# The own tile as PSUM seed and a VectorE add in the last layers, and the weighted layer in the same fused form

**Trace summary.** The page is one execution under the profiler, slowest core; times in us unless marked ns, Lnnn a source line. Parts: engine busy times, 40 slices in busy tenths (PEclk is TensorE's granted clock), DMA queues, the critical chain, the costliest instruction groups (busy, mean ns, idle before and its releaser), DMA issues. The chain is left out here.

```text
span 8722.9 us, 182638 instructions
## 1 busy us (share of the span) xinstructions
PE 5490.9 (63%) x31584; PEld 4343.1 (50%) x31585; DVE 5111.2 (59%) x18982; ACT 3242.2 (37%) x9436; POOL 5255.7 (60%) x5651
## 2 busy tenths in 40 slices
PE   5777721568656768888665764665333477677576
PEld 2333311458555655555555663530333466666566
DVE  7777765684468763334577985889888322122122
ACT  2555525006300872222111660024555334245145
POOL 3777725762575347777676337733666675575673
PEclk9888865779777998898777996889555699899799
DMA  0000026558555983333477994579444345355376
GB/s 13 1 1 1 1 76 208 141 158 260 162 147 151 332 268 92 93 91 93 108 156 163 290 274 119 157 202 253 133 133 132 92 132 146 88 138 150 104 196 184
DMA packets 1729197, 1230.46 MB, mean 141 GB/s; under 512 B 182370, under 2 KB 1603237, under 8 KB 1729079
## 3 DMA queue, kind: packets, MB, share of 16 engines
q1 hardware_dynamic: 1293878, 660.84, 26.4%
q0 software_dynamic: 208832, 464.95, 20.6%
q10 hardware_dynamic: 226368, 103.52, 4.1%
HBM read 686.74 MB, written 542.49 MB: 141 GB/s over the span
## 5 line engine op out<-in xcount | busy, mean ns | idle before, releaser
L1029 PE MATMUL ps<-ring,hot 128*128 x6272 | 1252.1, 370 | 1143.9 <-POOLq L949 732.0
L1029 PEld LDWEIGHTS ps<-ring,hot 128*128 128x128 f32 x6272 | 1115.8, 266 | 1280.5 <-issue 1276.1
L1207 POOL DMA_INDIRECT ring<-table,staged x1176 | 1168.6, 994 | 514.4 <-issue 305.3
L1010 DVE SCALAR_TENSOR_TENSOR acc<-acc,keep_now,ps 128x128 f32<-128x128 f32 (+1 forms) x3136 | 1075.4, 343 | 573.8 <-PE ps L1029 556.2
L1260 PE MATMUL ps<-own,ident 128*128 x4704 | 1015.3, 300 | 590.3 <-DVE hot L1234 527.2
L969 POOL DMA_INDIRECT ring<-table,staged x1176 | 1127.9, 959 | 396.2 <-issue 293.3
L1234 DVE TENSOR_TENSOR hot<-iota,rel_dst 128x512 f32<-128x512 f32 x588 | 391.7, 691 | 1450.8 <-ACT ps L1276 590.2
L1260 PEld LDWEIGHTS ps<-own,ident 128*128 128x128 f32 x4704 | 781.3, 209 | 652.8 <-issue 651.7
L1262 PE MATMUL ps<-ring,hot 128*128 x4704 | 973.9, 291 | 0.0
L1262 PEld LDWEIGHTS ps<-ring,hot 128*128 128x128 f32 x4704 | 780.0, 208 | 0.0
L1478 POOL DMA_DIRECT2D table<-out x294 | 220.9, 751 | 877.3 <-ACT out L1738 321.6
(11 more groups left out here) (388 smaller groups left out, 13226.3 us busy)
## 6 DMA issues: line engine op xcount, KB each, us to landing
own<-table SPq DMA_DIRECT2D x392, 256.0 KB
agg<-acc SPq DMA_DIRECT2D x1176, 64.0 KB
agg<-acc ACTq DMA_DIRECT2D x1176, 64.0 KB
h<-table SPq DMA_DIRECT2D x294, 256.0 KB
agg<-agg SPq DMA_DIRECT2D x294, 256.0 KB
table<-out POOLq DMA_DIRECT2D x294, 256.0 KB
x<-x SPq DMA_DIRECT2D x196, 256.0 KB
residual<-y POOLq DMA_DIRECT2D x196, 256.0 KB
```

The lines of the kernel that those rows point to most:

```text
L1010: dve.scalar_tensor_tensor(acc[:, q, 0:cols], acc[:, (q - 1) % SPT, 0:cols], keep[:, q:q + 1], k.ps[:, q % 8, 0:cols], ALU.mult, ALU.add). ...
L1029: pe.matmul(k.ps[:, q, 0:cols], hot[:, q, :], ring[:, bass.ds(places[q], cols)], start=True, stop=True).then_inc(s.step_done.sem, 1)
L1207: pool.indirect_dma_start(ring[:, q * D:(q + 1) * D], None, table, bass.IndirectOffsetOnAxis(ap=staged[:, b, q:q + 1], axis=0)).then_inc(k ...
```

**Old kernel.**

| | us |
|---|---|
| median of 3 runs (8718.45 to 8732.42) | 8726.83 |
| the profiled execution, own time | 8724.57 |
| its span | 8722.9 |

**Task.**

```python
# third layer: a graph convolution with edge weights
ew = concat([edge_weight, ones(n)])            # every node has a loop of weight 1
deg = segment_sum(ew, col); dinv = rsqrt(deg)
out = segment_sum((x @ W)[row] * (dinv[row] * ew * dinv[col])[:, None], col) + b
out = elu(out)                                 # then a batch norm over the nodes and a layer norm
# fourth layer: three convolutions without weights, a loop at every node
for l in range(3):
    h = x @ W[l]
    x = segment_sum(h[src] * (dinv[src] * dinv[dst])[:, None], dst) + b[l]
```

**Modification.**

1. `graph_pass` seeds PSUM with the own tile itself: one ACT copy of 4x128 columns per group (L1318 of the changed kernel) in place of four scaled instructions. PE's product with the identity goes, with its buffer and its zeros; a step is one product (L1301). PE loads 16 register values per eight steps, DVE 5 (4 before).
2. Row or residual are now added after `end`. An `addend` buffer holds them: in the first two passes ACT fills it (L1309, four instructions per group, after `begin`), in the last SP loads the residual into it. DVE adds `total = sums + addend` (L1274, 512 columns) after every half's one-hots; where no group is due, the register points at a spare block, so that the add is done on zeros: 196 adds a pass, 96 of them real, and two more behind the loop (L1278). SP's store waits for DVE's add (by a count that it loads, L1366) and no longer for `end`.
3. The weighted layer's summation becomes a `graph_pass(weighted=True)` without addend: four one-hots per half, each with its weight (L1259), then `end` scales by the node's factor and SP stores the finished rows.
4. `elu_pass` loads one array in place of two; the add and the scaled add become one add of the bias (L1886, 512 columns).
5. `plan_steps` works out the new tables once; the table of square roots of degrees goes.

```diff
-def graph_pass(k, table, out, out_scale, row=None, tiles=None):
+def graph_pass(k, table, out, out_scale, row=None, tiles=None, weighted=False):
...
-                        dve.tensor_tensor(hot[:, q:q + HALF, :], k.iota[:, :].unsqueeze(1).to_broadcast([P, HALF, P]),
-                                          k.rel[o][:, bass.ds(step + q, HALF)].unsqueeze(2).to_broadcast([P, HALF, P]),
-                                          ALU.is_equal).then_inc(s.onehot_ready.sem, 1)
+                        if weighted:
+                            for n in range(HALF):
+                                ins = dve.tensor_scalar(hot[:, q + n, :], k.iota[:, :],
+                                                        k.rel[o][:, bass.ds(step + (q + n), 1)],
+                                                        k.weight[:, bass.ds(step + (q + n), 1)],
+                                                        ALU.is_equal, ALU.mult)
+                        else:
...
+                        ins.then_inc(s.onehot_ready.sem, 1)
+                        if not adds_to:
+                            continue
+
+                        at = bass.ds(need[3 + half], BLOCK)
+                        dve.wait_ge(added.sem, adds + (region * 2 + half))
+                        dve.tensor_tensor(total[:, at], sums[:, at], addend[:, at], ALU.add).then_inc(added.sem, 1)
...
-                        pe.matmul(to, k.ident[:, :], own[:, bass.ds(owns[q], D)], start=False, stop=True,
-                                  skip_group_check=True)
...
+            def constants(lap, n):
+                for q in range(GT):
+                    ins = act.activation(block_of(addend, n % RING)[:, q, :], row[:, :], ACT.Copy,
+                                         scale=k.dinv_c[:, bass.ds((lap * UNROLL + n) * GT + q, 1)])
...
+                act.copy(k.ps[:, first:first + GT, 0:D], seed[:, r]).then_inc(seeded.sem, 1)
...
+            def turn(lap, n, more):
+                end(lap, n)
+                if more > 1:
+                    begin(lap, n + 2)
+                if more and row is not None:
+
+                    constants(lap, n + 1)
...
+                    turns = sp.value_load(k.ctl_added[0:1, bass.ds(lap * UNROLL + n, 1)], min_val=1, max_val=STEPS)
+                    sp.wait_ge(added.sem, added.at(turns))
...
+            def biased(t):
+                dve.wait_ge(k.sp_dma[t.r].sem, t.landed(1))
+                dve.tensor_tensor(tb[:, t.r], ab[:, t.r], k.b["gcn"][:, :, :], ALU.add).then_inc(s.x_ready.sem, 1)
...
-            lambda: sum_over_nodes(k, "dst", t1, D, k.agg, weighted=True),
-            lambda: elu_pass(k, t1, k.elu_out),
+            lambda: graph_pass(k, t1, t0, k.dinv_w, weighted=True),
+            lambda: elu_pass(k, t0, k.elu_out),
```

More of the change, by code:

```diff
@@ new lines, in _ @@
+                    c.wait()
+                    for part in range(2):
+                        dve.tensor_scalar(k.ctl_need[:, :, 3 + part], slot[:, part::2], float(RING), float(GT * D),
+                                          ALU.add, ALU.mult)
+                    c.mark(dve.tensor_scalar(full_row[:, 0, 0:GROUPS - 2], k.ctl_last[:, 1:GROUPS - 1], 2, None,
+                                             ALU.arith_shift_right))
+                    c.wait()
+                    dve.tensor_scalar(k.ctl_added[:, 0:GROUPS - 2], full_row[:, 0, 0:GROUPS - 2], 1.0, None, ALU.add)
@@ L872, in _ @@
+                    for part in range(2):
+                        dve.memset(k.ctl_added[:, GROUPS - 2 + part:GROUPS - 1 + part], halves + 1 + part)
                 dve.wait_ge(last_in, 16)
@@ L1159, in graph_pass @@
     LEAD = 5
+    BLOCK = GT * D
     laps = GROUPS // UNROLL
     loads = 1 if tiles is None else 2
-    seeded, finished = s.part_ready, s.out_ready
+    seeded, finished, added = s.part_ready, s.out_ready, s.second_add
+    adds_to = row is not None or tiles is not None
     top = s.step_done.base
@@ L1215, in _ @@
         def _(dve):
-            dve.memset(own[:, SLOTS * D:], 0.0).then_inc(zeroed, 1)
+            c = Chain(k.dve_chain, dve)
+            for buf in (sums, addend) if adds_to else ():
+                c.mark(dve.memset(buf[:, RING * BLOCK:], 0.0))
+            c.wait()
+            k.dve_chain.advance(c.n)
             with dve.Fori(0, STEPS // HOTS) as it:
@@ L1220, in _ @@
                 step = dve.snap(it * HOTS)
+                adds = dve.snap(it * (HOTS // HALF) + added.base)
                 for region in range(2):
@@ L1223, in _ @@
                         k.ctl_need[0:1, bass.ds(it * 2 + region, 1), :].rearrange("a m c -> a (m c)"),
-                        engines=[dve.engine], min_val=0, max_val=STEPS,
-                        skip_runtime_bounds_check_because="worked out by plan_steps, and masked below")[1]
+                        engines=[dve.engine], min_val=0, max_val=RING * BLOCK,
+                        skip_runtime_bounds_check_because="worked out by plan_steps, waits are masked below")[1]
                     dve.wait_ge(s.tiles_ready.sem, s.tiles_ready.at(need[0] & 1023))
@@ L1253, in _ @@
                         skip_runtime_bounds_check_because="worked out by plan_steps")[1]
-                    slots, banks, owns = (places[n * REGION:(n + 1) * REGION] for n in range(3))
+                    slots, banks = places[:REGION], places[REGION:]
                     for q in range(REGION):
```

130 lines of the change are left out of this document (63 added, 67 removed).

**Estimate beforehand.** No engine bounds the whole; gathers pace graph passes early, a four-engine loop late. Graph passes 160 us less, weighted sum 11 more, ELU pass 72 and planning 1 less: 222 less, forecast 8505 us, range 8400 to 8620.

**Outcome.** New time over old: 0.9759, so faster.

The changed kernel takes 8516.3 us (median of 4 runs, 8512.7 to 8520.0) against 8727.7 us for the kernel before (4 runs): a ratio of 0.9759, 95% interval 0.9742 to 0.9776. The forecast was 8505, range 8400 to 8620.

A forecast was written before the change was run, and what follows sets the result against it.

The forecast's parts named there:

- The seed off PE, onto ACT's copy: Graph passes: one 0.60 us ACT copy seeds PSUM, PE does one product a step; 57.5, 57.5 and 65.6 us less.
- The pace before: Late graph passes of the kernel before: 4.73 us a group, measured as 80 groups in 380 us.
- C: Loop time per group in a pass: 4.73 us before; forecast 3.83 in the first two, 3.68 last, 4.08 weighted.
- The formula: Time of a pass: 98·C + 617.5/C + 25 us, gathers ruling early and the four-engine loop late.
- 160: Forecast gain of the three graph passes in us: 57.5 + 57.5 + 65.6 − 3 (bare adds) − 18 (gathers).
- the margin of 0.23: Microseconds added to each worked-out loop time per group, since 4.50 was worked out and 4.73 measured.
- PE's clock stays low: Rival, graph and weighted passes: products cost 0.44 us at 1.2 GHz, loop 0.45 us more; 8616 us in all; chance 0.20.
- Gathers beside adds: Graph passes: DVE's adds lengthen POOL's gathers, 6 us a pass, 18 us in all, bounds 0 and 32.
- Adds as the bound, the slower rival: Rival, graph passes: DVE adds take 2.49 us beside GpSimd's work, 71 us more a pass; 8878 us in all; chance 0.04.
- Gathers everywhere: Rival: the loop gets short enough that gathers rule whole passes, 528 us each, weighted 517; 8333 us in all; chance 0.12.
- The weighted layer: Weighted summation as a graph pass: four weighted one-hots take 1.12 us, the pass 576 us against 565, 11 more.
- The ELU pass: ELU stage: a group falls from 2.59 to 1.85 us, set by memory at 285 GB/s; 72 us less.

**Why the prediction was right, and where its sizes were off.**

**The seed off PE, onto ACT's copy: right.** The pieces of the walk came out within 0.11 us of what was worked out, but for the last one. Taken back, the product costs 40 us in the graph passes, as the loop has it; four copies in place of one cost 33 in the profiled execution, less than half of the 75 that the loop would have it. The remaining 66 of the 139 us were not separated: order of ACT's work, and PE's register load of 16 values in place of 24 (1.10 us at least, forecast 1.1), are among them.

**The pace before: a mis-sized term.** All paces were worked out from 4.73 us a group. That is 80 groups in 380 us, a window that begins at the 18th group, where the gathers still rule (the 18th to the 28th came 5.42 us apart). Where the loop alone rules, the kernel before took 4.71, 4.57 and 4.62 us. So C fell by 0.86, 0.66 and 0.88 us, where 0.90, 0.90 and 1.05 were forecast. The formula itself holds: 98·C + 617.5/C falls with these paces by 55, 42 and 55 us, and with 6 off for the gathers that is 49, 36 and 49, against 52.1, 36.8 and 50.1 measured. So the 21 us that the graph passes' gain (139) falls short of 160 lie in the second and the third pass, and more of them in the pace before than in the pace after.

**The clock: a term left to the margin of 0.23.** This is the rival "PE's clock stays low", which I had at 0.20. It came half true. The clock did fall, to 0.66 to 0.69 over the graph passes, and the records show both levels, 0.21 us apart or 0.11. Of the last 50 groups of the three passes, those that ran wholly, or all but wholly, at the lower level (19, 20 and 18 of them) took 3.88, 3.90 and 3.93 us, those at the full one (11, 8 and 14) 3.69, 3.73 and 3.57. These groups may differ in other things too, and no experiment changed the clock alone, but the second product says the same: it kept the clock at 0.98 to 1.00 over the last 50 groups and made the pace 0.22 us worse than the changed kernel's mean, and 0.38, 0.41 and 0.39 worse than its groups at the full clock, near the 0.44 that two products cost. So the clock's mean price is an estimate of 0.17 us a group (0.22 against 0.39), and not 0.45, as it was low for part of the time only. C still came within 0.02 to 0.08 us of the forecast: the pace before was too high, the clock was not counted, and the two cancel. That is luck.

**Gathers beside adds: priced three times too high.** Gathers went from 992, 998 and 991 ns to 1023, 1020 and 1018, near the 27 ns that the row of one-hots had given. But only 12.5 of these are gone with the adds all but gone, and the passes gained 5.4 us by that and not 18. The other half of the growth is not the adds' work; what it is stays open. The estimate of 54 ns per one-hot was too low (116 by the weighted pass with wide ones, 58 × 392/196) and that per add too high (25). The Trainium skill, SBUF — State Buffer, § Who interferes with whom, says that a `tensor_tensor` with two SBUF inputs contends for the shared port with GpSimd's reads, and infers that writing descriptors is not touched. Here adds of 0.69 us moved a gather by 12.5 ns on average, so the inference nearly fits for them, and less well for the one-hots.

**Adds as the bound, the slower rival: false.** An add took 0.690 us beside gathers; the 2.49 of the earlier trace rows stand beside GpSimd's own elementwise work, of which there is none here. DVE did not idle before an add in the last pass (0.0).

**Gathers everywhere: nearer than I had it, but not reached.** In the graph passes POOL waits only 8.6, 14.7 and 6.1 us for slots. When the last gather of the last pass is issued, 11 groups are left, and the pass ends 46 us later. So the loop still rules the end, as the formula has it, and its backlog lies in the ring. "Only a third above what gathers allow late" was misread: 3.83 is half above 2.5. And the price of 528 us for a pass that only gathers rule was too low: it had 492 + 11 us of gathers, and the rows have 521 from the first to the last; with its 25 us beside them that is 546, an estimate.

**DVE would mostly wait for ACT: wrong.** 57.6 us for the copy, 195.4 for announced gathers.

**The weighted layer: right.** 574.7 against 576; the four one-hots with a weight are 1.11 us long (1.12), and taking them together gives 8.6 us back.

**The ELU pass: 13 us too little, since memory was put as the bound and PE is it.** The sum took 1.85 us a group from the memory's rate, over the 1.72 of PE. PE's pairs of products of one group and the next, in the middle of the stage of the changed kernel (start, length):

```profile
5897.74 1.02 PE L1915 MATMUL ps<-exp,ones_col 128*1 128x512 f32 x2
5898.60 1.02 PE L1915 MATMUL ps<-square,ones_col 128*1 128x512 f32 x2
5899.46 1.02 PE L1915 MATMUL ps<-exp,ones_col 128*1 128x512 f32 x2
```

A group takes 1.72 us, the price of the earlier trace rows. The windows of the middle of the stage, changed kernel and kernel before:

```profile
5830.00:5980.00 150.00, 149.61 (x349) 28.60 (x347) 141.39 (x260) 99.66 (x174) 66.24 (x87) 1.00 0.95 301
```

```profile
5830.00:6050.00 220.00, 159.25 (x340) 21.32 (x339) 220.00 (x596) 97.72 (x170) 63.77 (x85) 1.00 1.07 300
```

PE is busy for 149.61 of 150 us. The step that failed is the one that put 1.85 in place of 1.72, out of the 285 GB/s of the earlier trace rows; that is the rate of the whole stage with its idle ends. The middle had 300 already, the changed kernel has 301, and with PE relieved 327. (1.85 − 1.72) × 98 is 12.7 us, the whole miss. Outside the groups the stage kept its 16 us (270.1 − 98 × 2.59 = 16.3 before, 185.2 − 98 × 1.72 = 16.6 after).

**Planning: −1 was forecast, +2.6 stands in the table** for all that lies ahead, which holds untouched stages too. `plan_steps` alone went from 109.1 to 107.3 us, as forecast.

The two misses, 21 us less in the passes and 13 more in the ELU pass, cancel in part, which is why 8505 lies only 11 us off. That closeness is luck too.

**What to carry to other kernels.**

Where a loop over several engines sets the pace, walk it once from a timeline, piece by piece, and price each edit by how often a group hangs on that piece; the pace of the last phase alone, not busy time, then gives the gain. Take the pace before from groups that the loop alone rules: a window that reaches into the phase ahead overstates it, and the gain with it. Before taking work off TensorE, look at what the granted clock does at the lower rate, and put the higher product time into the sum in the share in which it appears. In such a loop put first what the next engine waits for: one wide unscaled copy and the next seed ahead of the scalings gave 38 us more in two passes.

**What the runs showed of the hardware that was not expected.**

- A register load of 5 values took 1.18 us at the median with rows 20 bytes apart and 0.59 with rows 32 bytes apart; 16 values on PE took 1.10 at least. So the pitch of the rows counts, and not the number of values alone; why was not tested.
- A gather's rows land late: an announcement one group behind makes POOL wait up to 2.45 us a group, 195.6 us in the last pass; two groups behind and three behind are alike.
- The memory gave 327 GB/s over 140 us to a stage that loads and stores at once, with VectorE as the bound.
- ACT copies 512 columns from SBUF into PSUM in 0.589 us, as fast as the other way (0.591 in the earlier trace rows). Four copies of 128 columns took 262 ns each.
- One wide one-hot with both inputs in SBUF, in place of four narrow ones, cost the gathers beside it 116 ns, an add of the same size 25 ns (12.5 a gather). Why they differ is open.
